# A bidirectional Mamba block on one core: the chunk's end rebuilt (residual z added by TensorE, one output job and one eviction, last statistics, normalization and store later)

## The chip, the cores and the metric

One core of a Trainium2 chip. The time is the device time of one execution in microseconds (us); a kernel's time is the median of its runs. Engines are called as the profile calls them: PE (TensorE), ACT (ScalarE), DVE (VectorE), POOL (GpSimd), SP (the queue that issues the DMAs).

## The reference

The input is 64 sequences of 750 x 64 numbers. Three successive frames make one token, so there are 64 x 250 tokens of 128 channels after the first projection `h`. On top of that stands one bidirectional Mamba block with two layer normalizations around it:

```python
h = tok(x)                                   # 64 x 250 x 128
z = (h - mean(h)) / sqrt(var(h) + 1e-5)      # over the 128 channels
f = mamba(z, f_...)                          # forward in time
b = flip(mamba(flip(z), b_...))              # backward in time
s = (f + b) * 0.5 + z
h = h + layernorm(s, ln_g, ln_b)
out = h + layernorm(h)                       # the last block adds no more than this for these inputs
```

`mamba` projects z to 2 x 256 channels, convolves over 4 steps, makes delta, B and C, and runs for each of 256 channels and 16 states the recurrence `state = exp(delta*A)*state + delta*B*x`, sums `C*state` over the states, gates, and projects back to 128 channels (`out_proj`).

## The kernel before

The 64 sequences are worked through in 32 **chunks** of two sequences (500 tokens, held as 4 tiles of 125 tokens by 128 channels where tokens lie on partitions). A chunk has two **phases**, d = 0 (forward) and d = 1 (backward). A phase has 16 **units** k = 0 to 15: unit k stands for two of the 16 states (pair k // 2) in one half of the 256 channels (k % 2). A place in the program is written (d, k) below. The kernel is software-pipelined: while phase m is scanned, the front of phase m+1 (convolution, gates, delta, u) is made, and the tail of the chunk before is finished.

Each unit takes this way:
- ACT: `decay` (L679) makes the factors `da` in two instructions, three units ahead. For four of the eight pairs it also makes `w` = u transposed times a column of B (L625).
- PE: `fill_g` fills the PSUM tile `g_ps` of a unit, either by eight transposes of `w` (L333) or by two products that spread B (L452, L453). There are two such tiles, so the fill of unit n+1 waits for the scan of unit n-1.
- DVE: for the pairs without `w`, `times_b` (L910) multiplies u in; then the scan (L923) writes `hc`.
- POOL: `times_c` (L824) multiplies `hc` by C, which SP spreads over the partitions pair by pair from DRAM (L299).
- PE: `add_up` adds up `hc` in `y_ps` by eight transposes (L333), three units behind its loop. ACT copies `y_ps` to `yts` at (d, 2) and (d, 3) of the next phase (`yt_copy`, L635), and PE needs that copy before DVE can gate y into `yg` (`gated`, L936, at k = 10 and 11).

The smaller products of PE (convolution L366, gates L375, x-projection, delta, the transposes of u and z, tokens L343, the output projection L428) are **jobs**, numbered by a table. They take turns in two PSUM banks `m_ps`: a job waits until the job two before it was evicted. ACT's silus (L573) evict the two convolution jobs in unit 4, and only then can the two gates jobs (L375) take the banks; ACT then evicts the gates (L580).

The chunk's end, before the change, for chunk i-1 during chunk i: `out_proj` in two jobs "tail" of two token tiles each, at (0, 13) and (0, 15), each evicted by ACT with scale 0.5 into one half of `s` (`out_half`, L643) in the same unit; `add_z` on POOL at (1, 6) (L829); statistics on DVE at (1, 7) (L896, L900), `power` on POOL at (1, 8), normalization `norm_q` on ACT at (1, 9) (L649); `residual` on POOL at (1, 10), three instructions (L834 to L838); the last statistics on DVE at (1, 12), `power` on POOL at (1, 13), `norm_out` on ACT at (1, 15) (four instructions, L660), and the store in SP's queue at (1, 15). On each engine the instructions stand in the order in which the loop over (phase, unit) writes them; every engine runs its own in that order and waits on semaphores.

Of the kernel before, what the change touches and what calls it, by code (L numbers as in the profile page):

```python
# [13 lines left out]
TAPS = 4  # L14
# [28 lines left out]

TURN, TAIL0, TAIL1, TOKENS = (0, 11), (0, 13), (0, 15), (1, 15)
STATS_Z, POW_Z, NORM_Z = (0, 1), (0, 3), (0, 7)
ADD_Z, STATS_Q, POW_Q, NORM_Q = (1, 6), (1, 7), (1, 8), (1, 9)
RESIDUAL, STATS_OUT, POW_OUT, NORM_OUT, STORE = (1, 10), (1, 12), (1, 13), (1, 15), (1, 15)

# [53 lines left out]
def all_jobs():  # L102


    jobs = [("tokens", 0, 0), ("turn", 0, 0)] + [j for _, j in front_jobs(0)]
    jobs += [("ut", 0, 0), ("ut", 0, 1), ("tokens", 1, 0)]
    for m in range(PHASES):
        i, d = divmod(m, 2)
        steps = front_jobs(m + 1) if m + 1 < PHASES else []
        steps += [(Y0, ("y", m - 1, 0)), (Y1, ("y", m - 1, 1))] if m > 0 else []  # L110
        steps += [(UT0, ("ut", m + 1, 0)), (UT1, ("ut", m + 1, 1))] if m + 1 < PHASES else []
        steps += [(TURN[1], ("turn", i + 1, 0))] if TURN[0] == d and i + 1 < NCH else []
        steps += [(TAIL0[1], ("tail", i - 1, 0))] if TAIL0[0] == d and i > 0 else []
        steps += [(TAIL1[1], ("tail", i - 1, 1))] if TAIL1[0] == d and i > 0 else []
        steps += [(TOKENS[1], ("tokens", i + 2, 0))] if TOKENS[0] == d and i + 2 < NCH else []
        jobs += [j for _, j in sorted(steps, key=lambda s: s[0])]
    return jobs + [("y", PHASES - 1, 0), ("y", PHASES - 1, 1), ("tail", NCH - 1, 0), ("tail", NCH - 1, 1)]

# [16 lines left out]
def audio_tower_kernel(nc, x_t, tok_w, tok_b, dirs, ln_g, ln_b, eye, eye3, minus_eye, out):  # L135


    with ExitStack() as ctx:
# [88 lines left out]
        yt_ready = sem("yt_ready")  # L227
        s_ready = sem("s_ready")
        q_ready = sem("q_ready")
# [16 lines left out]
        LOADED = 16 * len(loads)  # L246
        SETUP_DVE = 1 + RING + 1 + 1 + 2 * TAPS + 1 + 4

# [20 lines left out]
        def _(sp):  # L269
# [37 lines left out]
            for m in range(PHASES):  # L307
                i, d = divmod(m, 2)
                for k in range(UNITS):
                    if i > 0 and (d, k) == STORE:  # L310
                        store(i - 1)
                    if k == XPROJ + 1 and m + 1 < PHASES:
                        write_c(m + 1)
                    pair = (UNITS * m + k - 3) // 2 + CRING
                    if k % 2 == 1 and CRING <= pair < PHASES * PAIRS:
                        spread_c(pair)
                    if (d, k) == TOKENS and i + 3 < NCH:
                        fetch(i + 3)
            store(NCH - 1)
            sp.wait_ge(out_stored, 16 * NCH)  # L320
# [3 lines left out]
        def _(pe):  # L324
# [95 lines left out]
            def out_proj(c, part):  # L420

                for n in range(4):
                    wait_drained(pe, "y", 2 * c + n // 2, n % 2)
                m = bank("tail", c, part)
                for j in range(2):
                    at = (2 * part + j) * TP
                    for n in range(4):
                        mm = pe.matmul(m[0:TP, j * DM:(j + 1) * DM], yg[n // 2][:, n % 2, at:at + TP],  # L428
                                       outw[:, n // 2, n % 2, :], start=n == 0, stop=n == 3)
                mm.then_inc(job_filled, 1)  # L430

# [105 lines left out]
        def _(act):  # L537
# [12 lines left out]
            def norm_z(c):  # L550
                act.wait_ge(ln_ready[0], c + 1)
                if c >= 3:
                    act.wait_ge(s_ready, c - 2)
# [153 lines left out]
            for m in range(PHASES):  # L707
                i, d = divmod(m, 2)
                front = m + 1 < PHASES
                for k in range(UNITS):  # L710
# [27 lines left out]
                    if i + 1 < NCH and (d, k) == TURN:  # L738
                        zt_copy(i + 1)
                    if i > 0 and (d, k) == TAIL0:  # L740
                        out_half(i - 1, 0)
                    if i > 0 and (d, k) == TAIL1:
                        out_half(i - 1, 1)
                    for op in w_ops(W_ACT, m, k):
# [17 lines left out]
        def _(pool):  # L762
# [86 lines left out]
            for m in range(PHASES):  # L849
                i, d = divmod(m, 2)  # L850
                front = m + 1 < PHASES
                for k in range(UNITS):
# [33 lines left out]
        def _(dve):  # L886
# [39 lines left out]
            def gated(p, db):  # L926
# [52 lines left out]
            gated(PHASES - 1, 1)  # L979
            for n, ready in ((1, s_ready), (2, h1_ready)):  # L980
                dve.wait_ge(ready, NCH)
                dve.wait_ge((q_ready, out_ready)[n - 1], NCH - 1)
                statistics(n, s, NCH - 1)

# [44 lines left out]
```

## Time and profile before

| | |
|---|---|
| median of 3 runs | 3254.13 us (3252.90 to 3254.91) |
| span of the profiled execution | 3253.7 us |
| busy: DVE, ACT, POOL, PE | 92%, 92%, 91%, 90% of the span |
| one chunk in the steady state, from the same scan to the same scan | 98.96 us |

The profiled execution is known by its span alone, from its first to its last instruction; it lies 0.4 us under the median of the runs, which is what lies around the span. The four busy shares say that no engine has much room; which one ends a stage last has to be read from the waits. L numbers are lines of the kernel.

### The profile page before, as it was taken

To read this page: it belongs to the slowest core of one execution; us is meant where nothing else is said; L and a number is where in the kernel's file an instruction comes from. 1 tells how busy PE (TensorE), PEld (TensorE's weight loads), DVE (VectorE), ACT (ScalarE), POOL (GpSimd) and SP (SyncE) were. 2 spreads that over 40 slices of the span, in tenths; PEclk is the share of its full clock that TensorE was granted. 3 is DMA by queue.
4 is the path that set the end of the run, shared out by engine and by line. 5 is a ranking of instruction groups with operands and counts; after the bars stand their busy time and mean duration, and the time that the engine had idled before them with its cause. 6 is when DMAs were issued, how large, how long until landed. Compare 5 with 4: busy or idle time off the path is not lost.

```text
span 3253.7 us, 53223 instructions
## 1 busy us (share of the span) xinstructions
PE 2942.6 (90%) x18304; PEld 2247.0 (69%) x18304; DVE 3007.5 (92%) x2453; ACT 3002.9 (92%) x5633; POOL 2947.8 (91%) x1829
## 2 busy tenths in 40 slices
PE   6899999999999999999999999999999999999985
PEld 3677767767767767767777677677677676776774
DVE  4999999999999999999999999999999999999995
ACT  5999999999999999999999999999999999999984
POOL 3899999999999999999999999999999999999996
PEclk9999999999999999999999999999999999999998
DMA  2223222222322232222232222332222322322221
GB/s 83 94 78 100 94 86 95 84 94 92 96 86 91 83 98 91 92 92 91 84 98 91 91 92 78 96 97 92 92 91 79 101 93 90 92 83 92 90 84 44
DMA packets 102208, 290.53 MB, mean 89 GB/s; under 512 B 11371, under 2 KB 36150, under 8 KB 101942
## 3 DMA queue, kind: packets, MB, share of 16 engines
q1 hardware_dynamic: 101942, 287.12, 27.5%
q8 instruction: 150, 2.46, 0.3%
q14 instruction: 116, 0.95, 0.1%
HBM read 276.84 MB, written 10.24 MB: 88 GB/s over the span
## 4 chain that ended last, share of the span: by engine, by line
PE 47%; ACT 24%; DVE 14%; issue 11%; POOL 2%; SPq 0%; DVEq 0%; DMA 0%; ACTq 0%; POOLq 0%
PE y_ps L333 14%; ACT da L679 9%; PE g_ps L333 8%; PE m_ps L366 7%; DVE hc L923 7%; ACT w L625 6%; DVE g_ps L910 5%; PE m_ps L375 4%; PE m_ps L428 4%; ACT L666 3%; PE m_ps L382 2%; PE m_ps L343 2%; PE m_ps L389 2%; PE m_ps L333 2%; PE g_ps L452 2%
## 5 line engine op out<-in xcount | busy, mean ns | idle before, releaser
L824 POOL TENSOR_TENSOR hc<-hc,c_all 128x1000 f32<-128x1000 f32 x1024 | 2349.1, 2314 | 215.3 <-DVE hc L923 204.3
L923 DVE TENSOR_TENSOR_SCAN hc<-da,g_ps 128x1000 f32<-128x1000 f32 x1024 | 2244.9, 2225 | 133.6 <-PE g_ps L333 64.5
L679 ACT ACTIVATE da<-delta,a_neg 128x498 f32<-128x498 f32 x2048 | 1331.4, 699 | 5.4 <-DVE hc L923 4.6
L333 PEld LDWEIGHTS y_ps<-ident,hc 128*125 128x125 f32 x8192 | 1057.0, 196 | 270.6 <-issue 181.5
L333 PE MATMUL y_ps<-ident,hc 128*125 128x128 f32 x8192 | 1125.1, 282 | 17.2 <-POOL hc L824 16.2
L625 ACT ACTIVATE w<-ut,bt 125x256 f32<-125x256 f32 x2048 | 892.1, 496 | 0.4
L333 PE MATMUL g_ps<-ident,w 125*128 125x125 f32 x4096 | 572.6, 285 | 226.0 <-DVE hc L923 217.4
L333 PEld LDWEIGHTS g_ps<-ident,w 125*128 125x128 f32 x4096 | 468.3, 147 | 273.7 <-DVE hc L923 255.2
L910 DVE TENSOR_TENSOR g_ps<-u,g_ps 128x1000 f32<-128x1000 f32 x512 | 608.6, 1189 | 43.6 <-PE g_ps L453 43.6
L366 PE MATMUL m_ps<-zt,convw 128*128 128x500 f32 x1024 | 473.2, 584 | 0.9 <-ACT zt L562 0.9
L366 PEld LDWEIGHTS m_ps<-zt,convw 128*128 128x128 f32 x1024 | 189.0, 190 | 152.0 <-issue 122.0
L666 ACT ACT_TABLE_LOAD x191 | 245.1, 1283 | 3.4
L452 PE MATMUL g_ps<-dbl,pick 96*128 96x500 bf16 x512 | 198.6, 388 | 7.6 <-DVE hc L923 7.6
L453 PE MATMUL g_ps<-dbl,pick 96*128 96x500 bf16 x512 | 196.1, 383 | 0.0
L801 POOL TENSOR_TENSOR u<-delta,xc 128x500 f32<-128x500 f32 x128 | 159.3, 1245 | 19.4 <-ACT delta L598 19.4
L580 ACT ACTIVATE gate<-m_ps 128x500 f32<-128x500 f32 x128 | 75.2, 588 | 74.9 <-PE m_ps L375 74.9
L389 PE MATMUL m_ps<-dbl,dtw 8*128 8x500 f32 x256 | 132.3, 622 | 0.2 <-ACT bt L606 0.2
L428 PEld LDWEIGHTS m_ps<-outw,yg 128*125 128x125 f32 x1024 | 119.0, 187 | 15.7 <-ACT ut L612 9.4
L428 PE MATMUL m_ps<-outw,yg 128*125 128x128 f32 x1024 | 124.0, 274 | 6.3 <-ACT ut L612 5.2
L412 PE MATMUL m_ps<-xc,skipw 128*128 128x500 f32 x256 | 129.4, 587 | 0.0
L375 PE MATMUL m_ps<-zt,inw 128*128 128x500 f32 x256 | 122.3, 598 | 7.3 <-ACT xc L573 7.3
L612 ACT ACTIVATE ut<-m_ps 125x512 f32<-125x512 f32 x128 | 75.3, 589 | 50.2 <-PE m_ps L333 50.2
(58 smaller groups left out, 2202.3 us busy)
## 6 DMA issues: line engine op xcount, KB each, us to landing
c_all<-c_rows SPq DMA_DIRECT2D x512, 500.0 KB, 3.6
xin<-x_t SPq DMA_DIRECT2D x32, 375.0 KB, 7.5
out<-out_sb SPq DMA_DIRECT2D x32, 250.0 KB
c_rows<-dbl SPq DMA_DIRECT2D x64, 31.2 KB, 1.6
c_all<-f_conv_w SPq DMA_DIRECT2D x1, 512.0 KB
c_all<-b_conv_w SPq DMA_DIRECT2D x1, 512.0 KB
hc<-f_in_w SPq DMA_DIRECT2D x1, 128.0 KB
inw<-f_in_w SPq DMA_DIRECT2D x1, 128.0 KB
```

What stands on the lines that cost most here:

```text
L333: return pe.matmul(dst, src, ident[0:rows, 0:rows], start=first, stop=last, is_transpose=True, skip_group_check=True)
L366: mm = pe.matmul(columns(m), convw[d][:, k, db * 128:(db + 1) * 128], moving, start=k == 0, stop=k == TAPS - 1)
L375: pe.matmul(columns(m), inw[d][:, db * 128:(db + 1) * 128], moving, start=True, stop=True).then_inc(job_filled, 1)
L389: pe.matmul(m[:, 0:TC], dtw[DT0:XR, p % 2, db * 128:(db + 1) * 128], dbl[p % 2][DT0:XR, :], start=True, stop=True).then_inc(job_filled, 1)
L428: mm = pe.matmul(m[0:TP, j * DM:(j + 1) * DM], yg[n // 2][:, n % 2, at:at + TP], outw[:, n // 2, n % 2, :], start=n == 0, stop=n == 3)
L452: pe.matmul(g[:, LEAD:BANK], pick[:, 2 * r, :], upper(dbl[p % 2][0:K2, :]), start=True, stop=True)
L625: op = act.activation(w[w_index(p, r) % WRING][:, e, j, :], ut[p % 2][:, j, :], ACT.Copy, scale=bt[p % 2][:, j, 2 * r + e:2 * r + e + 1])
L666: act.add_instruction(mybir.InstLoadActFuncSet(name=nc.get_next_instruction_name(), act_func_set_id=which, ins=[], outs=[]))
L679: op = act.activation(states(da[n % RING])[j].rearrange("p (s t) -> p s t", s=SC)[:, :, 1:T], steps, ACT.Exp, scale=a_neg[:, p % 2, db, 2 ...
L824: pool.tensor_tensor(hc, hc, c_all[:, pair % CRING].rearrange("p n t -> p (n t)"), ALU.mult).then_inc(hc_ready, 1)
L910: dve.tensor_tensor(g, u[p % 2][:, db, :].unsqueeze(1).broadcast_to([128, 2, TC]), g, ALU.mult).then_inc(dbx_ready, 1)
L923: dve.tensor_tensor_scan(h[n % HRING][:], da[n % RING][:], across(g_ps[n % 2]), 0.0, ALU.mult, ALU.add).then_inc(scanned, 1)
```

## The change

- `out_proj` is one job "tail" in one bank of 512 columns. Its first half (token tiles 0 and 1) stands at (0, 14) on PE, its second at (0, 15). Each token tile gets a fifth product that accumulates 2 z: `twice`, a 125 x 125 matrix with 2 on the diagonal, made once by DVE, against z. With the eviction's scale of 0.5 this gives `(f + b) * 0.5 + z`.
- ACT evicts the whole tile with one instruction, `out_all`, at (1, 0).
- POOL's `add_z` is gone. DVE's statistics at (1, 7) wait for the eviction instead.
- The last statistics on DVE go from (1, 12) to (1, 14), `power` on POOL from (1, 13) to (1, 15), `norm_out` on ACT from (1, 15) to (0, 3) of the next chunk, and the store in SP's queue to (0, 3) as well.

```diff
-TURN, TAIL0, TAIL1, TOKENS = (0, 11), (0, 13), (0, 15), (1, 15)
+TURN, TAIL0, TAIL1, OUT_ALL, TOKENS = (0, 11), (0, 14), (0, 15), (1, 0), (1, 15)
-ADD_Z, STATS_Q, POW_Q, NORM_Q = (1, 6), (1, 7), (1, 8), (1, 9)
-RESIDUAL, STATS_OUT, POW_OUT, NORM_OUT, STORE = (1, 10), (1, 12), (1, 13), (1, 15), (1, 15)
+STATS_Q, POW_Q, NORM_Q = (1, 7), (1, 8), (1, 9)
+RESIDUAL, STATS_OUT, POW_OUT, NORM_OUT, STORE = (1, 10), (1, 14), (1, 15), (0, 3), (0, 3)
...
-        steps += [(TAIL0[1], ("tail", i - 1, 0))] if TAIL0[0] == d and i > 0 else []
-        steps += [(TAIL1[1], ("tail", i - 1, 1))] if TAIL1[0] == d and i > 0 else []
+        steps += [(TAIL1[1], ("tail", i - 1, 0))] if TAIL1[0] == d and i > 0 else []
...
-                    if i > 0 and (d, k) == STORE:
-                        store(i - 1)
+                    if i > 1 and (d, k) == STORE:
+                        store(i - 2)
...
             def out_proj(c, part):
-                for n in range(4):
-                    wait_drained(pe, "y", 2 * c + n // 2, n % 2)
-                m = bank("tail", c, part)
-                for j in range(2):
-                    at = (2 * part + j) * TP
+                if part == 0:
                     for n in range(4):
-                        mm = pe.matmul(m[0:TP, j * DM:(j + 1) * DM], yg[n // 2][:, n % 2, at:at + TP],
-                                       outw[:, n // 2, n % 2, :], start=n == 0, stop=n == 3)
-                mm.then_inc(job_filled, 1)
+                        wait_drained(pe, "y", 2 * c + n // 2, n % 2)
+                m = bank("tail", c, 0)
+                for j in range(2 * part, 2 * part + 2):
+                    at = j * TP
+                    for n in range(4):
+                        pe.matmul(m[0:TP, j * DM:(j + 1) * DM], yg[n // 2][:, n % 2, at:at + TP],
+                                  outw[:, n // 2, n % 2, :], start=n == 0, stop=False)
+                    mm = pe.matmul(m[0:TP, j * DM:(j + 1) * DM], twice[:], z[c % 3][:, j, :],
+                                   start=False, stop=True)
+                if part == 1:
+                    mm.then_inc(job_filled, 1)
...
-            def out_half(c, part):
+            def out_all(c):
                 if c > 0:
                     act.wait_ge(out_ready, c)
-                m = bank("tail", c, part)
-                act.activation(s[:, 2 * part:2 * part + 2, :].rearrange("p j n -> p (j n)"), m[0:TP, 0:2 * DM],
-                               ACT.Copy, scale=0.5).then_inc(drained[bank_of("tail", c, part)], 1)
+                m = bank("tail", c, 0)
+                act.activation(s[:].rearrange("p j n -> p (j n)"), m[0:TP, 0:NT * DM],
+                               ACT.Copy, scale=0.5).then_inc(drained[bank_of("tail", c, 0)], 1)
...
-            def add_z(c):
-                wait_drained(pool, "tail", c, 0)
-                wait_drained(pool, "tail", c, 1)
-                pool.tensor_tensor(s[:], s[:], z[c % 3][:], ALU.add).then_inc(s_ready, 1)
...
-                        dve.wait_ge(s_ready, i)
+                        wait_drained(dve, "tail", i - 1, 0)
```

PE from unit (0, 13) on, before. A name stands for its tiles whatever their number; x8 counts equal instructions in a row.

```order
L333 MATMUL g_ps<-ident,w 128x125 x8
L333 MATMUL m_ps<-ident,u 125x128 x4
L428 MATMUL m_ps<-outw,yg 125x128 x8
L333 MATMUL y_ps<-ident,hc 125x128 x8
L333 MATMUL g_ps<-ident,w 128x125 x8
L333 MATMUL y_ps<-ident,hc 125x128 x8
L452 MATMUL g_ps<-dbl,pick 128x500
L453 MATMUL g_ps<-dbl,pick 128x500
L428 MATMUL m_ps<-outw,yg 125x128 x8
```

The same place in the changed kernel, whose line numbers are a few higher (L429 is the projection, L431 the fifth product):

```order
L333 MATMUL g_ps<-ident,w 128x125 x8
L333 MATMUL m_ps<-ident,u 125x128 x4
L333 MATMUL y_ps<-ident,hc 125x128 x8
L333 MATMUL g_ps<-ident,w 128x125 x8
L429 MATMUL m_ps<-outw,yg 125x128 x4
L431 MATMUL m_ps<-z,twice 125x128
L429 MATMUL m_ps<-outw,yg 125x128 x4
L431 MATMUL m_ps<-z,twice 125x128
L333 MATMUL y_ps<-ident,hc 125x128 x8
L456 MATMUL g_ps<-dbl,pick 128x500
L457 MATMUL g_ps<-dbl,pick 128x500
```

The first half of the projection moved behind the fill of unit 15 (the second `g_ps<-ident,w`), and each half has ten products instead of eight; the second half stands where it stood.

ACT from the token eviction at (1, 15) to the silus at (0, 4), before:

```order
L547 ACTIVATE h<-m_ps 125x512
L660 ACTIVATE out_sb<-s,shift,gain 125x128 x4
L679 ACTIVATE da<-delta,a_neg 128x2x249 x2
```

and, with `yt_copy` at (0, 3), the end of that stretch in the changed kernel:

```order
L639 ACTIVATE yts<-y_ps 125x512
L629 ACTIVATE w<-ut,bt 125x256 x2
L664 ACTIVATE out_sb<-s,shift,gain 125x128 x4
L683 ACTIVATE da<-delta,a_neg 128x2x249 x2
L577 ACT_TABLE_LOAD
L577 ACTIVATE xc<-m_ps,convb 128x500 x2
L584 ACTIVATE gate<-m_ps 128x500 x2
```

`norm_out` now stands behind the second copy of y and ahead of the silus of the next phase.

DVE from (1, 11) on, before:

```order
L923 SCALAR_TENSOR_TENSOR hc<-da,g_ps 128x1000 x2
L896 BN_STATS stats<-s 125x6 x4
L900 BN_AGGR meanvar<-stats 125x2 x4
L923 SCALAR_TENSOR_TENSOR hc<-da,g_ps 128x1000 x3
L910 TENSOR_TENSOR g_ps<-u,g_ps 128x1000
```

and in the changed kernel:

```order
L917 SCALAR_TENSOR_TENSOR hc<-da,g_ps 128x1000 x4
L890 BN_STATS stats<-s 125x6 x4
L894 BN_AGGR meanvar<-stats 125x2 x4
L917 SCALAR_TENSOR_TENSOR hc<-da,g_ps 128x1000
L904 TENSOR_TENSOR g_ps<-u,g_ps 128x1000
```

The last statistics moved two scans down.

## Rows read from the trace of the kernel before

**Rows 1.** The page, busy time of each engine, its share and count.
```profile
PE 2942.6 (90%) x18304; PEld 2247.0 (69%) x18304; DVE 3007.5 (92%) x2453; ACT 3002.9 (92%) x5633; POOL 2947.8 (91%) x1829
```

**Rows 2.** Waits, whole run: engine and line, released by, total, times, longest.
```profile
DVE hc L923 <- PE g_ps L333: 64.5, 41, 1.9
```

**Rows 3.** The chain that ended last, one chunk: start, duration, what.
```profile
1680.88 1.75 PE m_ps L428 x16
1682.63 0.87 PE y_ps L333 x8
...
1683.95 1.68 PE m_ps L366 x4
...
1692.53 0.05 ACT yts L635
...
1697.17 1.96 PE m_ps L375 x4
```

**Rows 4.** Timeline of DVE, one chunk: start, duration, instruction, idle before.
```profile
1679.70 2.24 DVE L923 TENSOR_TENSOR_SCAN hc<-da,g_ps 128x1000 f32<-128x1000 f32 x1 [1.93 <-PE g_ps L333]
...
1700.55 1.21 DVE L910 TENSOR_TENSOR g_ps<-u,g_ps 128x1000 f32<-128x1000 f32 x1 [0.48 <-PE g_ps L453]
...
1723.95 0.87 DVE L896 BATCH_NORM_STATS2 stats<-s 125x6 f32<-125x128 f32 x4 [0.71 <-POOL s L838]
...
1725.16 6.46 DVE L923 TENSOR_TENSOR_SCAN hc<-da,g_ps 128x1000 f32<-128x1000 f32 x3
1731.53 1.18 DVE L910 TENSOR_TENSOR g_ps<-u,g_ps 128x1000 f32<-128x1000 f32 x1
...
1738.47 0.85 DVE L896 BATCH_NORM_STATS2 stats<-h 125x6 f32<-125x128 f32 x4
...
1778.66 2.24 DVE L923 TENSOR_TENSOR_SCAN hc<-da,g_ps 128x1000 f32<-128x1000 f32 x1 [1.94 <-PE g_ps L333]
```

**Rows 5.** Timeline of PE, the same chunk.
```profile
1674.17 1.04 PE L333 MATMUL g_ps<-ident,w 125*128 125x125 f32 x8 [0.35 <-ACT w L625]
...
1678.55 1.02 PE L333 MATMUL g_ps<-ident,w 125*128 125x125 f32 x8
...
1680.28 0.39 PE L452 MATMUL g_ps<-dbl,pick 96*128 96x500 bf16 x1
...
1725.10 1.02 PE L333 MATMUL g_ps<-ident,w 125*128 125x125 f32 x8
...
1747.63 1.86 PE L375 MATMUL m_ps<-zt,inw 128*128 128x500 f32 x4
```

**Rows 6.** Timeline of ACT, the same chunk.
```profile
1696.43 1.25 ACT L573 ACTIVATE xc<-m_ps,convb 128x500 f32<-128x500 f32 x2
...
1733.16 1.64 ACT L660 ACTIVATE out_sb<-s,shift,gain 125x128 f32<-125x128 f32 x4
...
1742.46 0.60 ACT L635 ACTIVATE yts<-y_ps 125x512 f32<-125x512 f32 x1
...
1746.36 1.25 ACT L573 ACTIVATE xc<-m_ps,convb 128x500 f32<-128x500 f32 x2
```

**Rows 7.** Timeline of POOL, the same chunk.
```profile
1702.78 1.27 POOL L829 TENSOR_TENSOR s<-s,z 125x512 f32<-125x512 f32 x1
1704.27 2.32 POOL L824 TENSOR_TENSOR hc<-hc,c_all 128x1000 f32<-128x1000 f32 x1 [0.22 <-DVE hc L923]
```

**Rows 8.** Stretches: length; busy of PE, PEld, DVE, ACT, POOL; granted clock; DMA.
```profile
1718.00:1724.00 6.00, 4.90 (x24) 4.60 (x23) 5.15 (x4) 5.35 (x12) 5.84 (x6) 0.50 0.24 85
1670.00:1676.00 6.00, 4.01 (x33) 3.69 (x34) 6.00 (x4) 6.00 (x13) 6.00 (x3) 1.00 0.30 109
369.00:373.00 4.00, 4.00 (x21) 3.86 (x21) 2.64 (x2) 3.95 (x7) 4.00 (x3) 0.58 0.36 130
```

**Rows 9.** Timeline of ACT, the token eviction in two early chunks.
```profile
346.06 0.58 ACT L547 ACTIVATE h<-m_ps 125x512 f32<-125x512 f32 x1
...
445.62 0.58 ACT L547 ACTIVATE h<-m_ps 125x512 f32<-125x512 f32 x1
```

More of the change, by code:

```diff
@@ L112, in all_jobs @@
         steps += [(TURN[1], ("turn", i + 1, 0))] if TURN[0] == d and i + 1 < NCH else []
-        steps += [(TAIL0[1], ("tail", i - 1, 0))] if TAIL0[0] == d and i > 0 else []
-        steps += [(TAIL1[1], ("tail", i - 1, 1))] if TAIL1[0] == d and i > 0 else []
+        steps += [(TAIL1[1], ("tail", i - 1, 0))] if TAIL1[0] == d and i > 0 else []
         steps += [(TOKENS[1], ("tokens", i + 2, 0))] if TOKENS[0] == d and i + 2 < NCH else []
         jobs += [j for _, j in sorted(steps, key=lambda s: s[0])]
-    return jobs + [("y", PHASES - 1, 0), ("y", PHASES - 1, 1), ("tail", NCH - 1, 0), ("tail", NCH - 1, 1)]
+    return jobs + [("y", PHASES - 1, 0), ("y", PHASES - 1, 1), ("tail", NCH - 1, 0)]
 JOB = {j: n for n, j in enumerate(all_jobs())}
@@ L162, in audio_tower_kernel @@
         half = sb("half", [TP, NT])
+        twice = sb("twice", [TP, TP])
         xin = sb("xin", [K2 + 1, 2, TC])
@@ L227, in audio_tower_kernel @@
         yt_ready = sem("yt_ready")
-        s_ready = sem("s_ready")
         q_ready = sem("q_ready")
@@ L246, in audio_tower_kernel @@
         LOADED = 16 * len(loads)
-        SETUP_DVE = 1 + RING + 1 + 1 + 2 * TAPS + 1 + 4
+        SETUP_DVE = 1 + RING + 1 + 1 + 1 + 2 * TAPS + 1 + 4
         def states(tile):
@@ L318, in _ @@
                         fetch(i + 3)
+            store(NCH - 2)
             store(NCH - 1)
@@ L552, in norm_z @@
                 if c >= 3:
-                    act.wait_ge(s_ready, c - 2)
+                    act.wait_ge(job_filled, filled_at("tail", c - 3, 0))
                 for j in range(NT):
@@ L739, in _ @@
                         zt_copy(i + 1)
[L740 to L743, printed above, removed]
+                    if i > 0 and (d, k) == OUT_ALL:
+                        out_all(i - 1)
                     for op in w_ops(W_ACT, m, k):
@@ L749, in _ @@
                         norm_q(i - 1)
-                    if i > 0 and (d, k) == NORM_OUT:
-                        norm_out(i - 1)
+                    if i > 1 and (d, k) == NORM_OUT:
+                        norm_out(i - 2)
+            norm_out(NCH - 2)
             yt_copy(PHASES - 1, 0)
             yt_copy(PHASES - 1, 1)
-            out_half(NCH - 1, 0)
-            out_half(NCH - 1, 1)
+            out_all(NCH - 1)
             norm_q(NCH - 1)
@@ L868, in _ @@
                     if i > 0:
-                        if (d, k) == ADD_Z:
-                            add_z(i - 1)
                         if (d, k) == POW_Q:
@@ L878, in _ @@
             times_c(TOTAL - 1)
-            add_z(NCH - 1)
             power(1, NCH - 1)
@@ L931, in gated @@
                 if p > 1:
-                    dve.wait_ge(job_filled, filled_at("tail", p // 2 - 1, 1))
+                    dve.wait_ge(job_filled, filled_at("tail", p // 2 - 1, 0))
                 dst = yg[d][:, db, :].rearrange("p (s t) -> p s t", s=SC)
@@ L943, in _ @@
             dve.tensor_copy(pick[:], eyes[:, 0:NS].unsqueeze(2).broadcast_to([K2, NS, 128])).then_inc(setup_dve, 1)
+            dve.tensor_scalar(twice[:], ident[0:TP, 0:TP], 2.0, None, ALU.mult).then_inc(setup_dve, 1)
             for d in range(2):
@@ L979, in _ @@
             gated(PHASES - 1, 1)
[L980 to L983, printed above, removed]
+            wait_drained(dve, "tail", NCH - 1, 0)
+            dve.wait_ge(q_ready, NCH - 1)
+            statistics(1, s, NCH - 1)
+            dve.wait_ge(h1_ready, NCH)
+            dve.wait_ge(out_ready, NCH - 1)
+            statistics(2, s, NCH - 1)
 def kernel(x, L0_tok_weight, L0_tok_bias, L0_attn_ln_g, L0_attn_ln_b, L0_ffn_W, L0_ffn_b, **attn):
```

## The prediction

> **What bounds the kernel now.** I read the page first: four engines are each busy for 90 to 92% of the span [rows 1], so no share names the bound. The waits come next: the longest wait of DVE is its scan's for PE's fill, 64.5 us in all, about 2 a chunk [rows 2]. The chain that ended last tells who carries a chunk. From unit (0, 13) to (1, 3) it lies on PE without a break, through the second half of the projection (1.75) and the add-ups (0.87 each), to the second `yts` copy on ACT at 1692.53; from there on ACT to the gates on PE at 1697.17 [rows 3]. Last come the timelines of one chunk in the steady state. A chunk lasts from 1679.70 to 1778.66, 98.96 us. DVE has three gaps in it: 1.93 before the scan of (0, 15), 0.48 before `times_b` of (1, 6), 0.71 before the last statistics [rows 4]. That is 3.12 us a chunk; all else on DVE is seamless. So PE, ACT and DVE take turns as the bound, none by more than a microsecond, and an edit has to be followed through the whole chunk. I do that with the old clock times of this chunk, plus what each engine has gained or lost.
>
> **Part 1: the projection moves and grows (0, 13 to 1, 6).** The second half took 1.75 for 16 passes, 0.109 each [rows 3]: eight fp32 products, two passes each. The added product has the projection's shape (128 columns move, 125 are held), so ten products take 2.19. Four more products a chunk are 0.88 on PE. PE starts this stretch at 1674.17, held by ACT's `w` [rows 5]. A fill or an add-up takes 0.87, the transposes of u half of that. So PE was ready for the first half at 1675.48 and, since the fill of (0, 15) behind an add-up started at 1678.55 [rows 5], the first half held it for 2.20: 1.75 of work and the rest a wait for ACT's copy of `ut`, whose bank it took. Now an add-up starts at 1675.48, the fill of (0, 15) at 1676.35, the first half at 1677.22 (its bank is free by then), an add-up at 1679.41, the fill of (1, 0) at 1680.28. Before the change that fill started at 1680.28 too [rows 5]: half of the added work takes the place of the wait. The gap of 1.93 closes, since the fill of (0, 15) now ends at 1677.4, before the scan ahead of it does (1679.70 - 1.93 = 1677.77). But PE was on the chain here, and then comes the second half with 0.44 more. So PE and ACT reach the `yts` copy, the silus and the gates 0.44 later, the last at 1697.61, and `times_b` of (1, 6) starts at 1700.99 instead of 1700.55. DVE, early by nearly a microsecond at (1, 0), waits there again. **+0.44 a chunk.** What was late at the scan of (0, 15) is late at (1, 6).
>
> The removal of `add_z` costs and brings nothing here: it takes 1.27 on POOL, but POOL then still waited 0.22 for the scan before its next product [rows 7]. Without it POOL waits some 1.5. The eviction by one instruction at (1, 0) spares ACT its two waits and a little work; ACT's second `yts` copy waits for PE in either case. The statistics at (1, 7) wait for that eviction, which is some 20 us old. The odd number of jobs a chunk swaps the banks; the second convolution job, two behind the tail, is filled from (1, 2) on, a whole unit after the tail's eviction, so no wait is added.
>
> **Part 2: the last statistics (1, 12 to 0, 0).** Everything comes here 0.44 late. The scan of (1, 12) ends at 1723.24 + 0.44 = 1723.68 (1723.95 less the gap of 0.71), and the scan of (1, 13) follows at once. Scans take 2.12 (1725.16 to 1731.53 holds three) [rows 4], so it ends at 1725.80. But the fill of (1, 14) on PE starts at 1725.10 + 0.44 and takes 1.02 [rows 5]; with 0.13 to the scan (1678.55 + 1.02 before 1679.70, at the 1.93 gap) the scan starts at 1726.69. POOL's gap turns into PE's, of 0.89, because PE runs here at half its clock: 0.50 between 1718 and 1724 [rows 8]. Then scan to 1728.81, statistics 1.21 to 1730.02, scan of (1, 15) to 1732.14, against 1731.53 before. That is +0.61, so **+0.17 a chunk** from this part. `power` behind POOL's product of (1, 14) costs POOL the same time two units later.
>
> **Part 3: `norm_out` ahead of the silus (0, 3).** Its four instructions keep ACT 1.54 (1.64 less the overlap of 0.10) [rows 6]. Taken away at (1, 15) they free nothing: ACT waits for PE at the second `yts` copy. That copy needs PE's last add-up, which stands behind the fill of (0, 3), which needs the scan of (0, 1). The scan ends 0.61 later than 1738.47 [rows 4], at 1739.08; 0.13 to PE (the same lag taken), fill 0.44 (from the end of the add-up at 1682.63 + 0.87 to the convolution at 1683.95), convolution 1.68 and add-up 1.04 give 1742.37 [rows 3, 5], against 1742.46 before [rows 6]. From that copy to the silus it was 3.90, and `norm_out` now stands between: the silus start at 1747.81 instead of 1746.36. In phase 1 the gates follow the silus by 0.74 (1696.43 and 1697.17) [rows 3, 6], so here at 1748.55, against 1747.63 before [rows 5]: 0.92 later. Gates that wait for the silus take 0.10 more (1.96 and 1.86) [rows 3, 5]. Unit (0, 6) thus starts 1.02 late, and ACT's long work behind the gates, up to the `w` with which part 1 began, by as much. 0.61 of it is there already, so **+0.41 a chunk**. The store at (0, 3) keeps SP until `norm_out` ends at about 1745.2; the spread of C behind it waits for POOL's product of (0, 1) anyway, and POOL wants it five units later, over 10 us at 2.12 a scan.
>
> **The end.** `add_z` leaves the last chain (1.27), two evictions become one, and eight passes are added (0.87): -0.4.
>
> **Sum.** The tail stands in 31 chunks, the moved `norm_out` in 30 of them: 31 x 0.44 + 31 x 0.17 + 30 x 0.41 - 0.4 = 13.6 + 5.3 + 12.3 - 0.4 = 30.8 us.
>
> **The clock.** In two early chunks (346.06 to 445.62) the same eviction came back after 99.56 us [rows 9], 0.6 over the steady 98.96, and there the clock was down for a second time, 0.58 between 369 and 373 [rows 8]. The steady chunk has one slow stretch, on PE's idle time; one that is longer by 1% will shift against whatever sets it. I take a chunk in three with the second one: 31 x 0.6 / 3 = +6 us. Lower bound nothing, upper bound all chunks, +19. So 3253.7 + 30.8 + 6 = 3290.5 for the span; the median of before lies 0.4 above its span, so **3291 us**.
>
> **The Trainium skill's rule.** Between 1670 and 1676 PE does nothing but transposes, with waits between, and its clock is 1.00, the level of 2.4 GHz; between 1718 and 1724 the same kind of work ran at 0.50, 1.2 GHz [rows 8]. The Trainium skill, TensorE: Matmul & The Clock Gate, Part 4: PE-mode transpose, says that transposes do not count as PE being busy. The first of these rows speaks against the rule as a whole, the second for it. By this rule the change would hurt, since it takes eight true products out of (0, 13) and leaves a longer stretch of transposes ahead of a stretch where PE carries the chain. That is rival C.
>
> **The rivals.**
> - A, as worked out: 3274 to 3304 (without the clock term 3285; with it in all chunks 3304; 10 us below that if part of 3 hides by 0.3 a chunk). Chance 0.64.
> - B, the lags of 0.1 to 0.7 that I carry over are smaller and the losses of parts 1 and 3 come only by half: 0.44 + 0.41 become 0.4, and part 2 nothing: +13, so 3259 to 3274. Chance 0.10. All of it hidden, within 0.2%: 0.05.
> - C, the clock falls on PE's chain from (0, 13) on. Six microseconds of half clock, as at 1718 [rows 8], hold 3 us of full-speed work, so it costs up to 3 a chunk: +93 if in all, +25 if in a quarter, so 3315. For it: idle PE just ahead of that place. Against: the clock held there in the rows. It decides from one chunk in seven. Chance 0.10 above 3304.
> - D, faster: ACT and PE have room, and DVE keeps what it gains. It gains 0.87 at (1, 0) (`times_b` was at 1679.70 + 2.16; now its fill starts at 1680.28, and 0.71 later it may go) and 0.71 at (1, 12). For that PE would have to reach (1, 6) 1.3 us sooner. 31 x 1.58 = 49, so 3205; half of it 3230. For it: DVE is the busiest engine by the page, and its largest gap is closed. Against: the chain lies on PE and ACT in just that stretch. Chance 0.11.
>
> **Numbers.** The range takes A whole, B, no change, and most of C's near side: 3252 to 3312, some 0.84. A alone is 3274 to 3304. A measurement tells about 0.2%, 6.5 us, from no change. Faster 0.11, same 0.05, slower 0.84.
>
> **What would show it.** The chunk's length should be near 100.1. The scan's wait before (0, 15) gone; a wait of 1.3 us or more before `times_b` of (1, 6), released by PE L457; no wait of the statistics for POOL, but 0.9 before the scan of (1, 14), for PE; 0.4 before (0, 6). ACT's wait for the gates in (0, 4) nearly gone. If the chunk is shorter than 98.96, the error is in part 1 or 3: PE or ACT had slack that I did not see. If it is over 101, look for a granted clock of 0.5 after (0, 12).

## The result and the profile after

The changed kernel takes 3293.36 us (median of 4 runs, 3290.01 to 3295.57), the one before in the same rounds 3253.52 us (3252.39 to 3254.91). The ratio is 1.012, interval 1.0107 to 1.0132: 1.2% slower. The forecast was 3291, slower. That the sum is within 3 us is partly luck: the schedule's part was forecast too large and the clock's too small, as shown below.

The page first: busy time of each engine, over a span of 3293.8 us.

```profile
PE 2960.2 (90%) x18560; PEld 2277.8 (69%) x18560; DVE 3014.8 (92%) x2454; ACT 3002.0 (91%) x5601; POOL 2908.7 (88%) x1797
```

Against [rows 1], POOL has lost 39 us of work, PE has gained 18 and DVE 7, and ACT is unchanged. The time went into waits. These are the waits of the whole run (engine and line, released by, total, times, longest):

```profile
POOL hc L826 <- DVE hc L917: 281.0, 244, 2.7
...
DVE g_ps L904 <- PE g_ps L457: 126.3, 94, 29.0
...
ACT yts L639 <- PE y_ps L333: 99.7, 114, 2.2
...
DVE hc L917 <- PE g_ps L333: 35.6, 68, 1.6
```

DVE's scan waits for PE 35.6 us where it waited 64.5 [rows 2], so the gap before (0, 15) has gone. But `times_b` waits for PE 126.3 us instead of 43.6 (in both sums 28 to 29 us lie ahead of the first chunk), and ACT's `yts` copy 99.7 instead of 9.3. POOL, relieved of `add_z`, only waits longer for the scan.

DVE, two chunks in the steady state (start, duration, instruction, in brackets the idle time ahead and who ended it):

```profile
2177.28 1.20 DVE L904 TENSOR_TENSOR g_ps<-u,g_ps 128x1000 f32<-128x1000 f32 x1 [0.45 <-PE g_ps L457]
...
2277.10 1.20 DVE L904 TENSOR_TENSOR g_ps<-u,g_ps 128x1000 f32<-128x1000 f32 x1 [1.10 <-PE g_ps L457]
...
2306.14 1.21 DVE L904 TENSOR_TENSOR g_ps<-u,g_ps 128x1000 f32<-128x1000 f32 x1 [1.11 <-PE g_ps L457]
...
2322.51 2.24 DVE L917 TENSOR_TENSOR_SCAN hc<-da,g_ps 128x1000 f32<-128x1000 f32 x1 [0.21 <-PE g_ps L333]
2326.15 1.20 DVE L904 TENSOR_TENSOR g_ps<-u,g_ps 128x1000 f32<-128x1000 f32 x1 [1.41 <-PE g_ps L457]
...
2352.00 2.24 DVE L917 TENSOR_TENSOR_SCAN hc<-da,g_ps 128x1000 f32<-128x1000 f32 x1 [0.78 <-PE g_ps L333]
```

The second to fifth line are (0, 6), (1, 0), (1, 5) and (1, 6) of one chunk, the last is its scan of (1, 14). Held against [rows 4]: 1.93 before (0, 15) and 0.71 before the statistics are gone, 0.48 before (1, 6) has become 1.41, and 1.10, 1.11, 0.21 and 0.78 are new. The 1.11 at (1, 0) is what is left of the old 1.93: DVE gained some 0.8 there and lost it again, and more, up to (1, 6). The first line is (0, 6) of the chunk ahead, where the gap is only 0.45.

PE from the fill of (0, 14) to the gates of phase 1, in the chunk that begins at 2158:

```profile
2199.49 1.04 PE L333 MATMUL g_ps<-ident,w 125*128 125x125 f32 x8 [0.34 <-ACT w L629]
...
2201.68 1.02 PE L333 MATMUL g_ps<-ident,w 125*128 125x125 f32 x8
2202.54 1.04 PE L429 MATMUL m_ps<-outw,yg 128*125 128x128 f32 x8
...
2205.61 0.39 PE L456 MATMUL g_ps<-dbl,pick 96*128 96x500 bf16 x1
...
2222.94 1.53 PE L375 MATMUL m_ps<-zt,inw 128*128 128x500 f32 x3 [0.40 <-ACT xc L577]
```

From the fill of (0, 14) the prediction placed the fill of (0, 15) at +2.18, the first half at +3.05 and the fill of (1, 0) at +6.11; the trace has +2.19, +3.05 and +6.12. The last line shows PE waiting 0.40 for ACT's silus, the point at which DVE's head start is lost.

ACT around `norm_out` at (0, 3):

```profile
2267.54 0.60 ACT L639 ACTIVATE yts<-y_ps 125x512 f32<-125x512 f32 x1 [0.40 <-PE y_ps L333]
...
2268.83 1.64 ACT L664 ACTIVATE out_sb<-s,shift,gain 125x128 f32<-125x128 f32 x4
...
2272.99 1.25 ACT L577 ACTIVATE xc<-m_ps,convb 128x500 f32<-128x500 f32 x2
```

The second `yts` copy waits 0.40 for PE, then `norm_out` (1.54), and the silus start 5.45 after the copy, against 3.90 in [rows 6]. The prediction had 5.44. Behind the silus ACT waits for the gates at (0, 4): 1.13 in the kernel before, 0.69 here, and 0.26 for the second of them in both.

The chunks no longer have one length. ACT's token eviction (the same instruction as in [rows 9]) comes at

```profile
450.59 0.57 ACT L551 ACTIVATE h<-m_ps 125x512 f32<-125x512 f32 x1
...
2158.42 0.57 ACT L551 ACTIVATE h<-m_ps 125x512 f32<-125x512 f32 x1
...
2257.73 0.60 ACT L551 ACTIVATE h<-m_ps 125x512 f32<-125x512 f32 x1 [0.75 <-PE m_ps L343]
...
2358.49 0.58 ACT L551 ACTIVATE h<-m_ps 125x512 f32<-125x512 f32 x1
...
2960.59 0.58 ACT L551 ACTIVATE h<-m_ps 125x512 f32<-125x512 f32 x1
```

in the changed kernel, so one of these chunks takes 99.31 and the next 100.76, and the 25 chunks from 450.59 to 2960.59 take 100.40 on average. In the kernel before the 25 chunks from 445.62 [rows 9] end at

```profile
2920.44 0.58 ACT L547 ACTIVATE h<-m_ps 125x512 f32<-125x512 f32 x1
```

which is 98.99 each. The chunks' average has grown by 1.41 us. What differs from chunk to chunk is the granted clock. Three stretches: length, busy time of PE, PEld, DVE, ACT, POOL, then the clock and the DMA.

```profile
2345.00:2348.00 3.00, 0.98 (x9) 0.98 (x10) 3.00 (x2) 3.00 (x7) 2.92 (x3) 1.00 0.46 171
2348.00:2351.00 3.00, 3.00 (x18) 3.00 (x18) 3.00 (x2) 2.63 (x5) 2.92 (x3) 0.58 0.03 8
2186.00:2202.00 16.00, 13.16 (x103) 11.39 (x102) 15.74 (x11) 15.99 (x32) 16.00 (x10) 1.00 0.27 95
```

It falls to half, 1.2 GHz, behind PE's idle time at (1, 11), as in [rows 8], but now in some chunks only, and in others it falls behind (0, 6) or (1, 6).

The end of the kernel, DVE's last `gated` and the statistics that follow, after and before:

```profile
3268.66 0.68 DVE L930 TENSOR_TENSOR yg<-gate,m_ps 128x500 f32<-128x500 f32 x1 [0.59 <-PE m_ps L333]
3274.94 0.88 DVE L890 BATCH_NORM_STATS2 stats<-s 125x6 f32<-125x128 f32 x4 [5.60 <-ACT s L647]
```

```profile
3228.19 0.68 DVE L936 TENSOR_TENSOR yg<-gate,m_ps 128x500 f32<-128x500 f32 x1 [0.60 <-PE m_ps L333]
3234.80 0.87 DVE L896 BATCH_NORM_STATS2 stats<-s 125x6 f32<-125x128 f32 x4 [5.93 <-POOL s L829]
```

6.28 us after and 6.61 before: the end gained 0.33, 0.4 was forecast.

### The profile page after: what moved, and what is told of

It is laid out like the page before. It is cut to its first block, busy times and chain, and to the rows that moved or that the text cites. A ratio compares the mean times of both kernels' runs of the same rounds, so it can differ in the third digit from the quotient of the medians.

```text
span 3293.8 us, 53545 instructions
## 1 busy us (share of the span) xinstructions
PE 2960.2 (90%) x18560; PEld 2277.8 (69%) x18560; DVE 3014.8 (92%) x2454; ACT 3002.0 (91%) x5601; POOL 2908.7 (88%) x1797
## 4 chain that ended last, share of the span: by engine, by line
PE 50%; ACT 28%; issue 8%; DVE 8%; POOL 3%; DVEq 0%; ACTq 0%; POOLq 0%
PE y_ps L333 15%; ACT da L683 10%; PE m_ps L366 8%; ACT w L629 7%; PE g_ps L333 6%; DVE hc L917 5%; PE m_ps L375 4%; PE m_ps L429 3%; ACT L670 3%; POOL hc L826 3%; ACT L577 2%; PE g_ps L456 2%; PE g_ps L457 2%; DVE g_ps L904 2%; PE m_ps L382 2%
## 5 line engine op out<-in xcount | busy, mean ns | idle before, releaser
L917 DVE TENSOR_TENSOR_SCAN hc<-da,g_ps 128x1000 f32<-128x1000 f32 x1024 | 2249.5, 2227 | 105.6 <-PE g_ps L333 35.6
L904 DVE TENSOR_TENSOR g_ps<-u,g_ps 128x1000 f32<-128x1000 f32 x512 | 609.8, 1191 | 126.3 <-PE g_ps L457 126.3
L333 PEld LDWEIGHTS g_ps<-ident,w 125*128 125x128 f32 x4096 | 487.3, 150 | 251.0 <-DVE hc L917 239.3
L639 ACT ACTIVATE yts<-y_ps 125x512 f32<-125x512 f32 x128 | 76.3, 596 | 100.5 <-PE y_ps L333 99.7
L429 PE MATMUL m_ps<-outw,yg 128*125 128x128 f32 x1024 | 132.9, 272 | 1.0 <-DVE yg L930 1.0
L429 PEld LDWEIGHTS m_ps<-outw,yg 128*125 128x125 f32 x1024 | 124.2, 187 | 6.2 <-issue 1.2
```

Of the source, the lines that this page charges most:

```text
L333: return pe.matmul(dst, src, ident[0:rows, 0:rows], start=first, stop=last, is_transpose=True, skip_group_check=True)
L904: dve.tensor_tensor(g, u[p % 2][:, db, :].unsqueeze(1).broadcast_to([128, 2, TC]), g, ALU.mult).then_inc(dbx_ready, 1)
L917: dve.tensor_tensor_scan(h[n % HRING][:], da[n % RING][:], across(g_ps[n % 2]), 0.0, ALU.mult, ALU.add).then_inc(scanned, 1)
```

## The experiments

Edits that use a helper's name stand for the lines shown in the change above. Ratios are to the kernel before, run on the same chip.

### The two halves of the change apart: e1 and e2

```diff
 # e1_tail_only: the changed kernel
-RESIDUAL, STATS_OUT, POW_OUT, NORM_OUT, STORE = (1, 10), (1, 14), (1, 15), (0, 3), (0, 3)
+RESIDUAL, STATS_OUT, POW_OUT, NORM_OUT, STORE = (1, 10), (1, 12), (1, 13), (1, 15), (1, 15)
 # e2_late_only: the kernel before
-RESIDUAL, STATS_OUT, POW_OUT, NORM_OUT, STORE = (1, 10), (1, 12), (1, 13), (1, 15), (1, 15)
+RESIDUAL, STATS_OUT, POW_OUT, NORM_OUT, STORE = (1, 10), (1, 14), (1, 15), (0, 3), (0, 3)
```

> The changed kernel with its late half undone: last statistics (1, 12), power (1, 13), norm_out and store (1, 15). What is left is one tail job with z added on PE and one eviction. Theory of the prediction: PE's extra half (0.44 a chunk) stands on the chain, so 3253.5 + 31 x 0.44 - 0.4 = 3267, up to 3273 if the clock's slow stretches shift. Rival (the product is hidden on PE, all of the loss comes from norm_out ahead of the silus): 3253. Rival (the loss is the projection's alone): 3293.

> The kernel before with the late half alone: last statistics (1, 14), power (1, 15), norm_out and store (0, 3); z stays on POOL, two tail jobs. Theory of the prediction: 31 x 0.17 + 30 x 0.41 = 17.6, so 3271, up to 3277 with the clock. Rival (a gap of 0.71 of DVE is gone and norm_out hides behind PE): 3254 - 31 x 0.71 = 3232.

Measured: e1 3273.95, ratio 1.0055 (1.004 to 1.007). e2 3273.38, ratio 1.0055 (1.004 to 1.007); before 3252.9. Each half costs 20 to 21 us by the medians, 18 by the ratios, and together they make the 40 of the whole. Neither half gains anything. DVE in one chunk of e2:

```profile
1662.25 1.21 DVE L912 TENSOR_TENSOR g_ps<-u,g_ps 128x1000 f32<-128x1000 f32 x1 [1.23 <-PE g_ps L454]
...
1689.99 2.24 DVE L925 TENSOR_TENSOR_SCAN hc<-da,g_ps 128x1000 f32<-128x1000 f32 x1 [1.93 <-PE g_ps L334]
...
1710.84 1.20 DVE L912 TENSOR_TENSOR g_ps<-u,g_ps 128x1000 f32<-128x1000 f32 x1 [0.49 <-PE g_ps L454]
```

No wait for POOL at the statistics, none before (1, 14), but 1.23 before (0, 6), where ACT's silus hold PE: the gap of 0.71 moved there and grew. The 0.17 of part 2 is not to be seen in such a chunk. The commonest length is 99.35 in e2 (about half of its chunks) and 99.40 in e1 (a third), which is 0.39 and 0.44 over 98.96; a few are shorter, down to 98.8 and 98.6. The rest of their 20 us comes from longer chunks in between, of up to 100.9 and 101.05, with a second or third slow stretch of the clock.

### The added products: e3

```diff
-                        pe.matmul(..., start=n == 0, stop=False)
-                    mm = pe.matmul(m[0:TP, j * DM:(j + 1) * DM], twice[:], z[c % 3][:, j, :],
-                                   start=False, stop=True)
+                        mm = pe.matmul(..., start=n == 0, stop=n == 3)
...
+            def add_z(c):                     # POOL, at (1, 6)
+                wait_drained(pool, "tail", c, 0)
+                pool.tensor_tensor(s[:], s[:], z[c % 3][:], ALU.add).then_inc(s_ready, 1)
```

> The changed kernel, with z added on POOL at (1, 6) again and four products a token tile instead of five; one tail job at (0, 14) and (0, 15), one eviction, late half kept. Theory of the prediction: PE carries the chain there, so all 0.88 us of the four products come back, 3293 - 27 = 3266, and POOL's 1.27 stays hidden. Rival (half of it was in a wait): 3293 - 14 = 3279. Rival (the removal of add_z was worth its time on POOL): 3293 or slower.

Measured: 3252.75, ratio 0.9999 (0.9989 to 1.0008). With z back on POOL all 40 us are gone, not 27. The schedule explains 27: chunks here take 98.93, and 99.83 with the products where the clock costs nothing (e6, below), so 0.90 a chunk. The other 13 I put down to the clock: nearly all chunks of e3 have one length and one slow stretch each. POOL's 1.27 is hidden, as forecast.

### The place of the last statistics and of norm_out: e4, e5 and e10

```diff
 # e4_norm_before: the changed kernel; e5_moves_only: e3 with the same places
+RESIDUAL, STATS_OUT, POW_OUT, NORM_OUT, STORE = (1, 10), (1, 13), (1, 14), (1, 15), (1, 15)
 # e10_norm_02: the changed kernel
+RESIDUAL, STATS_OUT, POW_OUT, NORM_OUT, STORE = (1, 10), (1, 14), (1, 15), (0, 2), (0, 2)
```

> The changed kernel with the last statistics at (1, 13), power at (1, 14), norm_out and store at (1, 15). It parts the place of norm_out from that of the statistics. Theory of the prediction: norm_out leaves the silus (-0.41), the statistics fill DVE's wait for the fill of (1, 14) (-0.88 at that place), and PE's +0.44 stays: between 3254 and 3268, say 3262. Rival (the place of norm_out is harmless, the statistics matter): 3290 with norm_out moved, as no gap of DVE reaches the end.

> The moves without the added products and without the late norm_out: one tail job at (0, 14) and (0, 15), one eviction at (1, 0), z on POOL at (1, 6), last statistics (1, 13), power (1, 14), norm_out and store (1, 15). Theory of the prediction: PE's chain is 0.44 a chunk shorter than before (the wait ahead of the first half is gone and nothing is added), DVE's gaps at (0, 15) and at the statistics are closed, so 3253.5 - 31 x 0.44 = 3240 or a little less, the fastest so far. Rival (the chain lies elsewhere and the clock shifts): 3254 to 3260.

> The changed kernel with norm_out and store at (0, 2) instead of (0, 3), so ahead of ACT's second wait for y_ps. Theory: ACT waits about 0.8 for PE at the second yts copy, so half of norm_out's 1.54 hides there, and the silus come 0.7 earlier: the 0.41 a chunk of part 3 come back, 3293 - 12 = 3281. Rival (norm_out costs ACT the same wherever it stands in the phase's first units): 3293.

Measured: e4 3349.03, ratio 1.0285 (1.0266 to 1.0303); e5 3321.36, ratio 1.0212 (1.0192 to 1.0233). Both expectations missed, by 87 and 81 us. I had given DVE its better place and forgotten who stands between: `power` on POOL. From e4's waits and its timeline of ACT:

```profile
ACT out_sb L663 <- POOL shift L779: 87.2, 32, 12.6
```

```profile
1275.69 1.65 ACT L663 ACTIVATE out_sb<-s,shift,gain 125x128 f32<-125x128 f32 x4 [2.78 <-POOL shift L779]
```

With `power` at (1, 14) POOL finishes it after ACT has reached `norm_out` at (1, 15): ACT waits 1.7 to 2.8 us in each of 30 chunks, 67 us in all. The other 20 of the 87 are two waits at the very end, which the kernel before has too (18). The loss of e5 is the same 67, and with the 27 of the products it is nearly e4's 96. The two places cannot lie one unit apart while POOL is this far behind. So e4 and e5 say nothing on the statistics alone; they do say that a late `norm_out` is needed once the statistics are late.

e10: 3267.93, ratio 1.0042 (1.0028 to 1.0056), 25 us faster than the changed kernel where 12 was expected. One unit earlier, `norm_out` fills ACT's wait for the second `yts` copy, and the gap at (0, 6) falls from 1.10 to 0.58. More than half of the chunks take 99.30, 0.53 below the 99.83 of the changed schedule, which is 16 us; 0.41 was forecast for the whole of part 3. The rest is again fewer long chunks.

### The clock: e6 and e7

```diff
                     if n >= LAG:
                         add_up(n - LAG)
+                    if front and m > 0 and (d, k) in ((1, 10), (1, 11)):
+                        idle = bank("ut", m + 1, 0)
+                        for _ in range(6):
+                            pe.matmul(idle[:, 0:128], skipw[:, d, 0, :], skipw[:, d, 1, :], start=True, stop=True)
```

The same edit in the changed kernel (e6) and in the kernel before (e7).

> The changed kernel with six unused fp32 products of 128 columns on PE at (1, 10) and again at (1, 11), in PE's idle time there (1.3 us each, results unread). Theory of the clock: the granted clock no longer falls at (1, 12), the fill of (1, 14) comes in time, and what the slow stretches cost at that place comes back: 0.8 in two chunks of three, so 3293 - 17 = 3276. Rival (the slow stretch is harmless or the products delay the fills): 3293 or slower.

> The kernel before with the same unused products at (1, 10) and (1, 11). The slow stretch at (1, 12) lay behind POOL's residual there, so theory: the clock stays up and the time does not change, 3254. Rival (half clock was on the chain in the kernel before as well): 3235 to 3245.

Measured: e6 3284.70, ratio 1.0102 (1.0087 to 1.0117); e7 3253.47, ratio 0.9996 (0.9986 to 1.0006). In both the slow stretch at (1, 12) is gone from every steady chunk. In the kernel before this changes nothing beyond the interval of 0.1%, so its slow stretch was free. In the changed kernel it gives back 6 to 9 us, by the ratios or by the medians, where 17 was expected. Token evictions and DVE of e6:

```profile
2052.18 0.60 ACT L555 ACTIVATE h<-m_ps 125x512 f32<-125x512 f32 x1 [0.79 <-PE m_ps L343]
...
2152.01 0.60 ACT L555 ACTIVATE h<-m_ps 125x512 f32<-125x512 f32 x1 [0.73 <-PE m_ps L343]
```

```profile
2020.74 1.21 DVE L908 TENSOR_TENSOR g_ps<-u,g_ps 128x1000 f32<-128x1000 f32 x1 [1.41 <-PE g_ps L457]
...
2039.19 8.62 DVE L921 TENSOR_TENSOR_SCAN hc<-da,g_ps 128x1000 f32<-128x1000 f32 x4
2047.73 0.85 DVE L894 BATCH_NORM_STATS2 stats<-s 125x6 f32<-125x128 f32 x4
...
2071.54 1.20 DVE L908 TENSOR_TENSOR g_ps<-u,g_ps 128x1000 f32<-128x1000 f32 x1 [1.13 <-PE g_ps L457]
...
2100.58 1.21 DVE L908 TENSOR_TENSOR g_ps<-u,g_ps 128x1000 f32<-128x1000 f32 x1 [1.11 <-PE g_ps L457]
```

The first fence is a chunk of 99.83. It still has a slow stretch, behind (1, 6), but the three chunks of e6 without any, the one from 951.75 for example, take 99.83 too. In the second the gaps are 1.41 at (1, 6), none within the four scans of (1, 11) to (1, 14) or ahead of the statistics, 1.13 at (0, 6) and 1.11 at (1, 0); with 0.22 at (1, 5) they sum to 3.87, against 3.12 before. This is the schedule of the changed kernel without what the clock costs: 0.87 over 98.96, of which the gaps show 0.75. About every third chunk of e6 still takes 100.5, and those have a slow stretch behind (0, 6).

### Toward a faster kernel: e8, e9, e11 and e12

```diff
 # e8: e3 with the places of the kernel before; e9: e8 with the unused products of e6
+RESIDUAL, STATS_OUT, POW_OUT, NORM_OUT, STORE = (1, 10), (1, 12), (1, 13), (1, 15), (1, 15)
 # e11: e3 with the unused products of e6 and
+RESIDUAL, STATS_OUT, POW_OUT, NORM_OUT, STORE = (1, 10), (1, 14), (1, 15), (0, 2), (0, 2)
 # e12: e11, and in dt_proj(p, db), ahead of the product
+                for _ in range(3 if p % 2 == 1 and db == 0 else 0):
+                    pe.matmul(m[:, 0:128], skipw[:, 0, 0, :], skipw[:, 0, 1, :], start=True, stop=True)
```

> One tail job at (0, 14) and (0, 15) and one eviction at (1, 0), but z on POOL and the last statistics, power, norm_out and store at their old places (1, 12), (1, 13), (1, 15). Part 1 without its added work. Theory: PE's chain is 0.44 a chunk shorter than in the kernel before, so a chunk of 98.5 and 3240; the new length may let the clock's slow stretches shift and take up to 6 us of it back. Rival (another chain of the same length stands behind it): 3254.

> The same as e8_moves_early with six unused fp32 products on PE at (1, 10) and again at (1, 11), results unread. Theory of the clock: no slow stretch at (1, 12) whatever the chunk's length, so 3240 or a few us less than e8_moves_early. Rival (the clock costs nothing at that place): the same as e8_moves_early.

> z on POOL, one tail job and one eviction as in e3_pool_z, norm_out and store at (0, 2), and the unused products at (1, 10) and (1, 11). Theory: e3_pool_z (3253) less the 12 us of the better place of norm_out and with the clock kept up: 3240. Rival (nothing adds up, the chunk stays at 98.9 since DVE and ACT are the bound together): 3253.

> e11_pool_z_norm_02_warm with three more unused fp32 products of 128 columns (0.66 us, results unread) on PE at (0, 6), ahead of the delta projection, whose products hold only 8 rows. In e11 a chunk takes 98.4 where the clock stays up and 99.4 where it falls behind that projection. Theory of the clock: the fall there is gone and every chunk takes about 98.4, so 3251 - 17 = 3234 to 3240, faster than both kernels by 0.4 to 0.6%. Rival (the products delay the fill of (0, 8) by 0.46 and that is on the chain): 3250. Rival (something else makes the long chunks): 3251 with long and short chunks as before.

Measured: e8 3252.71, ratio 1.000 (0.999 to 1.0009); e9 3252.10, 0.9994 (0.9985 to 1.0004); e11 3250.79, 0.9993 (0.9983 to 1.0002); e12 3262.16, 1.0029 (1.0019 to 1.0038). None beats the kernel before by more than the measurement tells. The 3240 expected of e8, e9 and e11 was missed, though the shorter chunks came: 98.53 in e9 and 98.4 in e11. Three token evictions of e11:

```profile
2125.72 0.60 ACT L554 ACTIVATE h<-m_ps 125x512 f32<-125x512 f32 x1 [0.85 <-PE m_ps L344]
...
2224.15 0.60 ACT L554 ACTIVATE h<-m_ps 125x512 f32<-125x512 f32 x1 [0.87 <-PE m_ps L344]
...
2323.69 0.60 ACT L554 ACTIVATE h<-m_ps 125x512 f32<-125x512 f32 x1 [0.87 <-PE m_ps L344]
```

The first chunk takes 98.43, the second 99.54. In the second PE does this behind the delta projection; below it the granted clock of two stretches and, ahead of them, of the same place in the first chunk, then DVE:

```profile
2247.83 1.96 PE L334 MATMUL y_ps<-ident,hc 128*125 128x128 f32 x8
2249.59 1.87 PE L334 MATMUL g_ps<-ident,w 125*128 125x125 f32 x8
```

```profile
2149.00:2152.00 3.00, 3.00 (x26) 2.60 (x25) 2.87 (x3) 2.97 (x6) 3.00 (x3) 1.00 0.52 167
...
2242.00:2248.00 6.00, 6.00 (x30) 3.17 (x29) 5.00 (x5) 5.97 (x12) 6.00 (x4) 1.00 0.30 91
2248.00:2251.00 3.00, 3.00 (x15) 3.00 (x16) 2.05 (x1) 2.97 (x5) 3.00 (x3) 0.50 0.56 173
```

```profile
2251.60 4.36 DVE L927 TENSOR_TENSOR_SCAN hc<-da,g_ps 128x1000 f32<-128x1000 f32 x2 [1.55 <-PE g_ps L334]
```

The clock falls at about 2248 though PE has no idle time in the 6 us ahead. What PE runs just ahead are four transposes that use 16 rows of the array and four passes that use 8, 2 us in all. The same work stands in the first chunk, and there the clock stays at 1.00; so these rows alone do not decide it. The add-up takes 1.76 to the next instruction instead of the 0.97 of the first chunk, the fill 1.67, and the scan of (0, 8) starts 1.55 late. That is what took back the 0.44 and more.

e12 put three full products ahead of that projection. Nearly all of its steady chunks take 99.16 to 99.20, with the clock up or with a slow stretch behind (1, 6) only, and the three with a slow stretch behind (0, 6) take about 100.4; so that stretch does make the difference of length. Whether the products kept the clock up there or the new length of the chunk did, e12 does not part. And the time is worse than e11's. PE of e12 at this place (L391 are the added products, L392 the delta projection), DVE, and then two pieces of the chain that ended last:

```profile
2253.12 0.60 PE L400 MATMUL m_ps<-ident,dbl 16*125 16x16 f32 x4
2253.66 0.94 PE L391 MATMUL m_ps<-skipw 128*128 128x128 f32 x6
2254.52 1.94 PE L392 MATMUL m_ps<-dbl,dtw 8*128 8x500 f32 x4
2256.39 1.14 PE L334 MATMUL y_ps<-ident,hc 128*125 128x128 f32 x8
```

```profile
2258.52 4.37 DVE L929 TENSOR_TENSOR_SCAN hc<-da,g_ps 128x1000 f32<-128x1000 f32 x2 [1.17 <-PE g_ps L334]
```

```profile
2268.75 2.25 DVE hc L929
...
2271.04 1.07 PE g_ps L334 x8
```

From the transposes of B to the add-up PE needs 3.27 here, against 2.01 in e11 (2245.82 to 2247.83): 1.26 more for 0.66 of work, since the delta projection ran into the small transposes before and now stands apart. The scan of (0, 8) waits 1.17, and in the chain it is then DVE's scan of (0, 11), no longer ACT's `w`, that releases PE's stretch with the fill of (0, 13). The rival of e12 is the one that held: the products stand on the chain. It too was undersized, at 3250.

## Why the prediction came out right, and where it was wrong

**Part 1 is shown.** PE's times from the fill of (0, 14) to the gates came as worked out, to 0.01, with the wait before (0, 15) closed and `times_b` of (1, 6) later. e1's commonest chunk is 0.44 longer. Without the added products and with all else at its place (e9) a chunk is 98.53 where the clock is up, 0.43 shorter than before: the term of 0.88 for the products, and that half of it filled a wait, both hold. That `add_z` brings nothing is shown by e3.

**Part 2 failed as a term of its own.** The forecast was a gap of 0.89 before the scan of (1, 14) in every chunk. It is there, 0.72 to 0.94, in 13 of 31 chunks only, those whose slow stretch falls on this fill; the sum took the slow stretch for fixed. With the clock up (e6) there is none.

**Part 3 was right in its mechanism, mis-sized in the gap.** `norm_out` delays the silus by 1.55 net (5.45 instead of 3.90), and PE waits for them. One sign did not come: ACT's wait for the gates at (0, 4) was to be nearly gone, and 0.69 of 1.13 is left. The gap at (0, 6) is 0.45 where the gap of part 2 came and 1.10 where it did not: the two share one loss, since the silus come late in either case. Parts 2 and 3 together were forecast at 0.58 and are 0.39 in e2 and 0.87 - 0.44 = 0.43 by e6. Over 31 chunks the schedule's share is thus 31 x 0.87 - 0.3 = 27 us, where the prediction had 30.8.

**The clock was undersized.** The term was 6 us, from one chunk in three with a second slow stretch at 0.6 each. Of the 25 chunks, 15 have a second one. The chunk's average is 100.40, the schedule's share 99.83, so the clock costs 0.57 a chunk, 14 us in the 25 chunks. Its mechanism as given (a chunk of another length shifts against what sets the slow stretch) fits the runs, but none of them shows it: the kernel before, at 98.96, and e3, at 98.93, have theirs at one place for many chunks and no loss from them; at 98.5, 99.3 or 99.8 it wanders. No run changed the length and nothing else, and what sets the length at which it stands still was not tried. The 0.4 added for what lies around the span was small as well: the changed kernel's profiled execution took 3295.57 for a span of 3293.8, which is 1.8.

**The rivals.** C, a slow stretch on PE's chain from (0, 13) on, did not come: between 2186 and 2202, which holds the idle time and the transposes ahead of the projection, the clock is 1.00. From 2191 on PE does nothing but transposes in it. The Trainium skill, TensorE: Matmul & The Clock Gate, Part 4: PE-mode transpose, says that transposes do not count as PE being busy. By this rule the clock would fall there; this stretch disagrees. D needed PE to reach (1, 6) 1.3 sooner, and PE was on the chain. B lost to e1 and e2.

**Open.** Why the clock falls behind (0, 6) in some chunks and not in others stays open; the runs show only that the same instructions stand there with and without the fall, and that the pattern differs between kernels whose chunks differ in length. A kernel with the chunk of e11 and with no slow stretch there, at no cost to the fill of (0, 8), would take 31 x 0.55 = 17 us less than e11, about 3234 (an estimate); e12 was not that kernel, and no other was tried.

## What to carry to other kernels

Where four engines are busy for 90% and hand the bound to each other within a chunk, closing a visible gap moves it to the next place where the engine meets the chain; follow the edit to the end of a whole period before counting a gain. Work taken off an engine that afterwards waits (POOL here) is worth nothing, and the same work put on the engine that carries the chain costs its full length. When a result has to pass several engines (statistics on DVE, `power` on POOL, `norm_out` on ACT), moving one step by a unit moves a wait to the next one: 1.7 to 2.8 us a chunk in e4.

## What the runs showed of the hardware

The granted clock fell to half with PE busy for all of the 6 us ahead, behind 2 us of fp32 work that used 8 and 16 rows of the array (2248 in e11); behind the same work in the chunk ahead it stayed at 1.00. In the kernel before, with chunks of 98.96, the fall came at one place chunk after chunk; in kernels whose chunks differ from it by 0.4 to 1% it wandered. That can eat a gain: e11's chunk with the clock up is 0.5% shorter than the one before, and its time is the same. Unused full products in PE's idle time kept the clock up and cost nothing there (e7, 0.9996), and cost 0.76 a chunk where a fill that DVE waits for stands behind them (e12, 99.16 against 98.4).
